# A two-stream transformer kernel: feed-forward kept at rank 32, staging buffers moved, two orders of steps rewritten, value products in narrower tiles

**Profile.** How to read it: one execution, slowest core, us unless ns; L and a number is a source line. 1 busy time by engine, 2 the same in 40 slices (tenths; PEclk the granted TensorE clock), 3 DMA queues, 4 the chain that set the end, 5 groups by cost and what they waited for, 6 DMA issues and landing times. The chain is left out here.

```text
span 1572.5 us, 28738 instructions
## 1 busy us (share of the span) xinstructions
PE 1305.3 (83%) x9322; PEld 755.7 (48%) x9322; DVE 1054.4 (67%) x3217; ACT 679.2 (43%) x1177; POOL 299.4 (19%) x807
## 2 busy tenths in 40 slices
...
DMA packets 36996, 28.89 MB, mean 18 GB/s; under 512 B 7881, under 2 KB 36129, under 8 KB 36833
## 3 DMA queue, kind: packets, MB, share of 16 engines
...
## 5 line engine op out<-in xcount | busy, mean ns | idle before, releaser
L788 ACT ACTIVATE right<-bank 128x512 f32<-128x512 f32 x280 | 162.7, 611 | 100.5 <-PE bank L1279 73.2
L1054 DVE TENSOR_SCALAR right<-right 128x1024 f32<-128x1024 f32 x168 | 110.5, 679 | 141.7 <-ACT right L788 140.9
L924 DVE TENSOR_REDUCE left<-bank 128x4 f32<-128x512 f32 x280 | 181.7, 680 | 18.2 <-PE bank L1173 16.8
L1125 PE MATMUL bank<-right,pairs 128*128 128x512 f16 x588 | 159.8, 391 | 29.4 <-DVE right L1003 16.6
L1171 PE MATMUL bank<-left 128*128 128x512 f16 (+1 forms) x448 | 125.9, 341 | 62.3 <-DVE left L924 45.1
L746 ACT ACTIVATE left<-bank 128x512 f32<-128x512 f32 x280 | 160.7, 616 | 32.2 <-PE bank L1192 32.0
L1024 DVE SCALAR_TENSOR_TENSOR right<-bank,right 128x128 f32<-128x128 f32 x448 | 125.6, 342 | 11.9 <-PE bank L1255 6.2
L1304 PE MATMUL bank<-right 128*64 128x256 f32 (+3 forms) x896 | 132.9, 439 | 0.0
L1255 PE MATMUL bank<-ew,right 128*128 128x128 f32 x896 | 121.3, 278 | 9.6 <-DVE right L1024 4.9
L1255 PEld LDWEIGHTS bank<-ew,right 128*128 128x128 f32 x896 | 113.2, 191 | 31.6 <-issue 18.1
L765 ACT ACTIVATE right<-bank 128x512 f32<-128x512 f32 x112 | 66.8, 597 | 122.7 <-PE bank L1125 121.4
...
## 6 DMA issues: line engine op xcount, KB each, us to landing
...
```

The source lines that it names most:

```text
L788: act.activation(h.wts[:, p % 2, u * S:(u + 1) * S], ps[:, :], ACT.Square, bias=1.0, scale=FEAT ** -0.5).then_inc(h.act, 1)
L924: dve.tensor_reduce(h.bmax[:, u * NT:(u + 1) * NT], ps[:, :].rearrange("p (b k) -> p b k", k=P), AX.X, ALU.max).then_inc(h.dve, 1)
L1054: dve.tensor_scalar(v, v, 1.0, None, ALU.add).then_inc(h.plus1, 1)
L1125: done = mm(out, left, right, start=first, stop=last)
```

**Old kernel.**

- median of the runs: 1577.41 us
- profiled execution, its own time: 1574.66 us
- its span in the trace: 1572.5 us
- PE busy (records): 1305.3 us, 83% (9322)
- DVE busy: 1054.4 us, 67% (3217)
- ACT busy: 679.2 us, 43% (1177)
- GpSimd busy: 299.4 us, 19% (807)
- mean granted TensorE clock: 0.938

**Reference program.**

```python
x = L0_attn_x                                    # 8 batches x 512 tokens x 128
x = x + 0.5 * L0_ffn(layernorm(x), ...)          # P = x@U1; H = gelu(P@V1 + b1); Q = H@U2; Q@V2 + b2, rank 32, width 512
x = x + L0_attn(layernorm(x), ...)               # 16 heads of 8, causal softmax, layernorm, Wo
x = x + 0.5 * L0_ffn(layernorm(x), ...)
x = x + 0.5 * L1_ffn(layernorm(x), ...)          # shared gated part + top 2 of 8 experts
x = x + L1_attn(layernorm(x), ...)               # 16 heads, causal weights (1 + q.k/4)^2 + 1, divided by their sum
x = x + 0.5 * L1_ffn(layernorm(x), ...)
```

**Patch.** The feed-forward multiplies by U1 (four copies of it side by side, so that the 32 low-rank rows arrive four times), makes an fp16 high and low part of the result on ACT and DVE, multiplies by three stacked fp16 parts of 64*V1, and after gelu multiplies by the four pieces of U2 in four 32-column tiles and then by V2, repeated for the four pieces. The staging of the attention (q, k parts, kall) moves from the first to the second weights' buffer, in both halves, and exponentials and squares wait for all of it only at the second group. The orders of steps and all tables of turns are new. The value products of half B go in 32-column tiles, and the output projection waits pair by pair.

```diff
 ORDER_A = listed("""
-    load stat.0 centre.0 norm.0 up0.0-1 down0.0-1 stat.1 centre.1 norm.1 qkv0 pad0.0 max.0-3 pad0.1 max.4-10
-    pad0.2 max.11-19 shift.0 max.20-22 shift.1 max.23-25 pad0.3 max.26-27 exp.0 max.28 exp.1-5 max.29
-    exp.6-7 max.30 exp.8-12 max.31-32 shift.2 max.33-34 exp.13-14 max.35-36 pv0.0 exp.15 max.37 exp.16
-    max.38 exp.17 max.39 exp.18-20 shift.3 turn.0 exp.21-26 pv0.1 exp.27-37 pv0.2 turn.1 exp.38-39 pv0.3
-    turn.2-3 stat.2 centre.2 norm.2 out0 stat.3 centre.3 norm.3 up0.2-3 down0.2-3""")
+    load stat.0 centre.0 norm.0 low.0 up0.0-1 down0.0-1 stat.1 centre.1 norm.1 qkv0 pad0.0 max.0-2 pad0.1 max.3-6
+    pad0.2 max.7-9 pad0.3 shift.0 max.10 max.11 max.12 max.13 exp.0 max.14 exp.1 max.15 exp.2 max.16 exp.3
+    max.17 exp.4 max.18 exp.5 max.19 shift.1 exp.6 max.20 exp.7 max.21 exp.8 max.22 exp.9 max.23 exp.10 max.24
+    exp.11 max.25 exp.12 max.26 pv0.0 exp.13 max.27 exp.14 max.28 exp.15 max.29 shift.2 turn.0 exp.16 max.30
+    exp.17 max.31 exp.18 max.32 exp.19 max.33 exp.20 max.34 exp.21 max.35 exp.22 max.36 pv0.1 exp.23 max.37
+    exp.24 max.38 exp.25 max.39 shift.3 turn.1 exp.26 exp.27 exp.28 exp.29 exp.30 exp.31 exp.32 pv0.2 exp.33
+    exp.34 exp.35 turn.2 exp.36 exp.37 exp.38 exp.39 pv0.3 turn.3 stat.2 centre.2 norm.2 out0 stat.3 centre.3
+    norm.3 low.1 up0.2-3 down0.2-3""")
 ORDER_B = listed("""
-    take stat.0 centre.0 split.0 router.0 gate.0-1 route.0 expert.0-7 stat.1 centre.1 split.1 qk1 v1.0-1
-    pad1.0 v1.2-3 pad1.1-3 sq.0-7 den.0 sq.8-9 num.0 sq.10-11 den.1 sq.12-14 num.1 sq.15-17
-    den.2 sq.18-19 num.2 sq.20-22 den.3 recip.0 sq.23-24 num.3 scale.0 sq.25-27 scale.1 den.4 sq.28-29 scale.2
-    num.4 sq.30 scale.3 sq.31 den.5 sq.32-34 out1.0 num.5 sq.35 den.6 sq.36-39 num.6 den.7 recip.1 num.7 scale.4-7
-    out1.1 stat.2 centre.2 split.2 router.1 gate.2-3 route.1 expert.8-15 store""")
+    take stat.0 centre.0 split.0 router.0 gate.0-1 route.0 expert.0-7 stat.1 centre.1 split.1 qk1 v1.0 pad1.0
+    sq.0-1 v1.1 sq.2-3 pad1.1 v1.2 sq.4 pad1.2 v1.3 sq.5 pad1.3 sq.6-7 den.0 sq.8-9 num.0 sq.10-11 sq.12 den.1
+    sq.13-14 num.1 sq.15-17 den.2 sq.18-19 num.2 sq.20-22 den.3 recip.0 sq.23-24 num.3 scale.0 sq.25-27 scale.1
+    den.4 sq.28-29 scale.2 num.4 sq.30 scale.3 sq.31-32 den.5 sq.33-34 out1.0 num.5 sq.35 sq.36-37 den.6
+    sq.38-39 num.6 den.7 recip.1 num.7 scale.4-7 out1.1 stat.2 centre.2 split.2 router.1 gate.2-3 route.1
+    expert.8-15 store""")
 
 CUT = ORDER_A.index("max 4")
 FRONT, BACK = ORDER_A[:CUT], ORDER_A[CUT:]
...
     if name == "up0":
         return [(f"up{f}", "act") for f in ((0, 1), (2, 3))[n % 2]]
+    if name == "low":
+        return [("p", "dve")]
     if name == "down0" and n % 2 == 0:
-        return []
+        return [("mix", "act")]
     if name in ("down0", "out0", "out1"):
         return [("y", "dve")]
     if name == "qkv0":
@@ -399,8 +405,10 @@
         epsilon = sb("epsilon", [P, NT])
         spare_dve = sb("spare_dve", [1, 1])
...
-        w1 = sb("w1", [P, F0])
-        w2 = sb("w2", [P, NF, D])
+        u1 = sb("u1", [P, NT * R0])
+        v1s = sb("v1s", [3 * R0, F0], F16)
+        u2 = sb("u2", [P, NF, R0])
+        v2 = sb("v2", [P, D])
...
             h.hid0 = h.probs[:, 1, 0:NF * S].rearrange("p (f s) -> p f s", f=NF)
-            p16 = h.probs[:, 0, :].bitcast(F16)
+            p16 = h.probs[:, 1, NF * S:].bitcast(F16)
             h.q0h, h.q0l, h.k0h, h.k0l = (p16[:, i * S:(i + 1) * S] for i in range(4))
             h.kall = p16[:, 4 * S:(4 + NG) * S].rearrange("p (g s) -> p g s", g=NG)
-            h.staging = h.probs[:, 0, 4 * S:]
+            h.low = h.probs[:, 1, NF * S:NF * S + S // 2].bitcast(F16)
+            h.mixed = h.probs[:, 0, 8 * S:9 * S]
+            h.staging = h.probs[:, 0, :]
             h.q0a = new([P, NG, S], F16)
             h.kpad0 = new([P, H0, S], F16)
...
-            h.k1a = h.yT[0:96, 0:NPAIR // 2, :].rearrange("p a s -> p (a s)").bitcast(F16)\
+            h.k1a = h.yT[0:96, NPAIR // 2:, :].rearrange("p a s -> p (a s)").bitcast(F16)\
                 .rearrange("p (a s) -> p a s", s=S)
-            w16 = h.wts[:, 0, :].bitcast(F16)
+            w16 = h.wts[:, 1, :].bitcast(F16)
             h.q1h, h.q1l, h.k1h, h.k1l = (w16[:, 2 * i * S:2 * (i + 1) * S].rearrange("p (t s) -> p t s", t=2)
...
             for n, name in enumerate(tiles):
                 sp.dma_start(tiles[name], source[name]).then_inc(w_first if n < NW_FIRST else w_rest, 16)
+                if name == "U2T":
+                    for j in range(3):
+                        sp.dma_start(V1[R0 * j:R0 * j + R0, :], source["V1"]).then_inc(w_ffn, 16)
+                    for j in range(NF):
+                        sp.dma_start(v2[R0 * j:R0 * j + R0, :], source["V2"]).then_inc(w_ffn, 16)
             sp.wait_ge(cleared, 1)
...
-            act.activation(w1[:, :], A1.ring[0][:, :], ACT.Copy).then_inc(lowrank_copied, 1)
-            act.activation(w2[:, :, :].rearrange("p a b -> p (a b)"), A1.ring[1][:, :], ACT.Copy)\
+            act.activation(u1[:, :], A1.ring[0][:, 0:NT * R0], ACT.Copy).then_inc(lowrank_copied, 1)
+            act.activation(u2[:, :, :].rearrange("p a b -> p (a b)"), A1.ring[1][:, 0:NF * R0], ACT.Copy)\
                .then_inc(lowrank_copied, 1)
...
+            def low(h, it, n, step):
+                ps = full(act, h, it, step, "p")
+                act.activation(h.low[:, :], ps[:, :], ACT.Copy).then_inc(h.low_hi, 1)
+
+            def down0(h, it, n, step):
+                if n % 2 == 0:
+                    ps = full(act, h, it, step, "mix")
+                    act.activation(h.mixed[:, :], ps[:, :], ACT.Copy).then_inc(h.act, 1)
+
             def up0(h, it, n, step):
                 for unit, _ in ring_uses(step):
                     f = int(unit[2:])
                     ps = full(act, h, it, step, unit)
-                    act.activation(h.hid0[:, f, :], ps[:, :], ACT.Gelu_apprx_tanh, bias=b1[:, f:f + 1])\
+                    act.activation(h.hid0[:, f, :], ps[:, :], ACT.Gelu_apprx_tanh, bias=b1[:, f:f + 1],
+                                   scale=1 / W_SCALE)\
                        .then_inc(h.act, 1)
 
             def qkv0(h, it, n, step):
@@ -738,7 +764,7 @@
...
             def exp(h, it, n, step):
                 g, u = divmod(n, NU0)
-                if n == 0:
+                if n == NU0:
                     act.wait_ge(h.kpad0_ready, it * NG + NG)
...
             def sq(h, it, n, step):
                 p, u = divmod(n, NU1)
-                if n == 0:
+                if n == NU1:
...
+            def low(h, it, n, step):
+                if h is A1 and isinstance(it, int) and it == 0 and n == 0:
+                    dve.wait_ge(w_ffn, 16 * (3 + NF))
+                    dve.tensor_scalar(v1s[:, :], V1, W_SCALE, None, ALU.mult).then_inc(v1_hi, 1)
+                    dve.wait_ge(v1_hi, 1)
+                    dve.scalar_tensor_tensor(out=v1s[2 * R0:, :], in0=V1[2 * R0:, :], scalar=W_SCALE, in1=v1s[2 * R0:, :],
+                                             op0=ALU.mult, op1=ALU.subtract).then_inc(v1_split, 1)
+                ps = full(dve, h, it, step, "p")
+                dve.wait_ge(h.low_hi, it * 2 + n + 1)
+                dve.tensor_tensor(h.low[R0:2 * R0, :], ps[R0:2 * R0, :], h.low[R0:2 * R0, :], ALU.subtract)\
+                   .then_inc(h.dve, 1)
 
...
-            mm(A1.ring[0][:, :], U1T, V1, start=True, stop=True)
+            for j in range(NT):
+                mm(A1.ring[0][:, R0 * j:R0 * j + R0], U1T, ident[0:R0, 0:R0], start=True, stop=True)
             for f in range(NF):
-                last = mm(A1.ring[1][:, f * D:(f + 1) * D], U2T[:, f * P:(f + 1) * P], V2[:, :], start=True, stop=True)
+                last = mm(A1.ring[1][:, R0 * f:R0 * f + R0], U2T[:, f * P:(f + 1) * P], ident[0:R0, 0:R0],
+                          start=True, stop=True)
             last.then_inc(lowrank, 1)
...
+            def low(h, it, n, step):
+
+                pe.wait_ge(h.act, drained(h, it, f"norm {(0, 3)[n]}", "lnT"))
+                ps = fill(pe, h, it, step, "p")
+                mm(ps[:, :], u1[:, :], h.lnT[:, :], start=True, stop=True).then_inc(h.filled, 1)
+
             def up0(h, it, n, step):
-                pe.wait_ge(h.act, drained(h, it, f"norm {(0, 3)[n // 2]}", "lnT"))
+                pe.wait_ge(v1_split, 1)
+                pe.wait_ge(h.dve, drained(h, it, f"low {n // 2}", "p"))
                 for unit, _ in ring_uses(step):
                     f = int(unit[2:])
                     ps = fill(pe, h, it, step, unit)
-                    mm(ps[:, :], w1[:, f * P:(f + 1) * P], h.lnT[:, :], start=True, stop=True).then_inc(h.filled, 1)
+                    mm(ps[:, :], v1s[:, f * P:(f + 1) * P], h.low[0:3 * R0, :], start=True, stop=True)\
+                        .then_inc(h.filled, 1)
 
             def down0(h, it, n, step):
 
 
-                first = n % 2 == 0
-                ps = fill(pe, h, it, f"down0 {n + 1}" if first else step, "y")
```

(107 more changed lines are left out.)

36 lines of the change are left out of this document (17 added, 19 removed).

**Forecast.** The prediction took the loop as bound first by TensorE, then by handovers around it. From 1577 us, -40 for the feed-forward after waits, +10 for its longer chain and -10 for exponentials between maxima gave about 1537 us, range 1495 to 1572.

**Effect.** Faster: a run takes 3.2% less time than it did.

| | before | after |
|---|---|---|
| median of the runs | 1578.95 us (4 runs, 1576.77 to 1582.15) | 1527.73 us (4 runs, 1525.86 to 1531.66) |
| ratio, 95% interval | | 0.9677 (0.965 to 0.9705) |
| span in the trace | 1572.5 us | 1525.3 us |
| PE busy / idle, by the records | 1305.3 / 267.2 us | 1249.5 / 275.8 us |
| table loads on ScalarE (1.28 us each) | 53 | 95 |

The kernel became 51 us, 3.2%, faster. The first lines of the page after: busy time, share and instructions of each engine.

What follows compares the result with a forecast made beforehand.

Steps and rivals of the forecast that it cites:

- 60 us less on PE: Feed-forward products in the loop: PE time falls from 132 us to 72 us, so 60 us less.
- A third of it is lost in waits: In the loop, a third of the 60 us freed on PE turns into new waits, leaving -40 us.
- The longer chain costs 10 us: Each feed-forward gains two ACT copies and a DVE subtraction, about 2 us, 16 times; mostly covered, 10 us given back.
- badly fitting weave: Way to slower: DVE and ACT, with added operations, end up on the path and transpose waits double: 1590 us; slower 0.09.
- 10 us from exponentials between the maxima: Exponentials placed between the DVE maxima cut PE's 45.1 us wait for them at L1171; 10 us of it expected.
- Value products give nothing: Value products in four tiles: 0.52 us against 0.54 us for 512 columns in two tiles; nothing counted.

**Why the forecast of 1537 us came out near 1528.**

The forecast was that PE bounds the loop, that keeping the feed-forward at rank 32 takes 60 us off PE, of which a third is lost in new waits, that the longer chain costs 10 us, the new order brings 10, the value products nothing. The sum, 1537 us with 1495 to 1572, held; its parts held less well. The feed-forward with its waits and its longer chain was put at 30 us and gave 31, but 51 us of PE time were saved instead of 60, and waits and chain together took 20 us instead of 30. Two errors cancelled, which is luck. The orders were put at 10 us and gave 18, at a place that the forecast didn't name. Below, "ahead of the loop" is the time until the first batch passes into half B's buffer in the loop, while two A halves run side by side; a turn is the time between two such copies, and the end the time from the last one.

**The main cause.** TensorE time of the feed-forward, taken away under orders that can use it. 131.7 us of PE became 80.6, and with the old feed-forward put back alone the kernel took 1558.81 us against the change's 1527.73, so 31 us are the feed-forward's. Another 18 us (1558.81 against 1577.2 for the kernel before, measured with it) come with the new orders, the moved staging, the narrow value products and the pairwise waits of the output projection. Of these only the value products were tried alone. The two parts don't add up freely: the new feed-forward in the orders of before made the kernel 57 us slower.

**"60 us less on PE": mis-sized, 51 us.** The low-rank input was put at 17.6 us and took 21.4; the product with V2 at 15 and took 18.9; the four-tile product at 17 and took 19.8; the fp16 up products at 22 and took 20.4. Part of it is the clock ahead of the loop, 0.84 there: of the 32 records of the low-rank input, the four in the "right" one of the two A halves that run side by side there took 1061 ns in the median, and the other 28 took 697. The rest may be that the rates came from long runs of products, while these are short groups behind waits; no run tests that.

**"A third of it is lost in waits": right under the new orders, wrong as a law.** There 31 us of 51 arrived, the cost of the chain included. By the traces, with their missing records counted in, PE's busy time fell by about 60 us when the new feed-forward replaced the old one under the new orders, as other products became faster too (clock 0.932 to 0.937), and its idle time rose by about 27, from 241 to 268 us. With only the up products cheaper, 45 us of PE time gave 25 us under the new orders but 6 to 8 us under the old ones (1570.8 against 1577.2, measured with it, or 1578.95). Under the old ones PE's recorded busy time fell by only 17.4 us, by about 9 with 24 records that this trace lacks, since untouched products slowed: the granted clock went from 0.938 to 0.915. If the clock is at one of two levels, the lower one held for 2 x (1 - clock) x span:

| kernel | median us | granted clock | at the lower clock, us | turn, us |
|---|---|---|---|---|
| before | 1578.95 | 0.938 | 195 | 190.1 |
| before, fp16 up products | 1570.8 | 0.915 | 267 | 189.1 |
| change with the old feed-forward | 1558.81 | 0.932 | 212 | 190.8 |
| the same, fp16 up products | 1533.63 | 0.936 | 196 | 186.7 |
| the change | 1527.73 | 0.937 | 192 | 184.9 |
| the change in the orders of before | 1633.51 | 0.892 | 353 | 199.4 |

So 72 us more at half speed, at 82% busy, is about 30 us of extra busy time, an estimate from these rows; 27.6 us were seen in the records, about 36 with the missing ones. The rows are profiled executions. Over all executions the median clock was 0.934 for the kernel before and 0.918 with fp16 up products, which by the same working is 49 us more at the lower level. The ranges don't meet (0.923 to 0.941, and 0.913 to 0.922), and the new feed-forward in the orders of before had 0.892 to 0.903, so neither fall is an accident of one execution; the small differences between the other rows may be. The forecast had no term for the clock. The Trainium skill, TensorE: Matmul & The Clock Gate, Part 1, says that the gate has two states and that the throttled one is the default, which activity releases; the traces agree on the two levels, with 5 us stretches at 0.50 and 1.00 and mixtures of both, and none under 0.50. Why the new orders keep the clock up while 45 us of work is taken out isn't settled. In the turns looked at in 5 us stretches, a light stretch comes before each fall or holds it, but not each light stretch brings a fall: in the change PE was busy for 2.77 us of 4.87 at 680 us, and the clock stayed at 1.00. Which step's place prevents a fall is open.

**"The longer chain costs 10 us": seen ahead of the loop only, and nothing over the whole kernel.** From the kernel with the new orders and fp16 up products to the change, PE's feed-forward work falls from 85.8 to 80.6 us, yet the stretch ahead of the loop grows from 194.6 to 203.6 us, while a turn shrinks by 1.8 us and the end by 6.1. In all, 5.2 us less PE work came with 5.9 us less time. That two A halves side by side can't hide each other's chain while an A half beside a B half can is the likely reason, not a tested one. Its real danger is where the steps stand: the new feed-forward in the orders of before, its steps placed by hand, took 1633.51 us, slower than no change at all. There PE's idle time grew from 267.2 to 324.1 us, and the 33 us saved in the feed-forward (131.7 to 98.8) were used up by other products that grew by 37 us at a clock of 0.892. The forecast named a badly fitting weave as the way to slower, with more waiting and 1590 us; the waits did grow, to more than was thought, and the lower clock came on top. How much a better placement in those orders would save is open.

**"10 us from exponentials between the maxima": wrong place.** With the old feed-forward put back, the new orders and what goes with them brought 18 us. By the traces the stretch ahead of the loop shrank by 15.8 us, while a turn went from 190.1 to 190.8 us. In the whole change the wait for the maxima did shrink, from 45.1 to 21.3 us, and the wait for the padded keys grew from 3.6 to 29.9 us.

**"Value products give nothing": borne out within some us.** In 64-column tiles again the kernel took 1532.96 us, with overlapping intervals; the products take 152.0 us of PE with narrow tiles and 151.9 with wide ones, there and in the kernel before.

**Not foreseen, and of little weight:** the new orders, which alternate exponentials and gelu more often, raised table loads from 53 to 95. With the gelu replaced by a copy, 53 loads fewer, the kernel took 1523.22 us, not distinguishable from the change. The Trainium skill, ScalarE: Activation LUTs, What ACT_TABLE_LOAD costs, gives 1283 ns for a load, as the traces have it. Its advice, under Table sets: the hidden batching unit, to batch activations by table set would buy little here: 53 loads, 68 us of ScalarE, were worth 4.5 us at a ScalarE that is idle half of the span.
